# Splitting the small dense layers into three products, and moving them later in the turn

**Profiler page.** The page is one execution under the profiler, slowest core; times in us unless marked ns, Lnnn a source line. Parts: engine busy times, 40 slices in busy tenths (PEclk is TensorE's granted clock), DMA queues, the critical chain, the costliest instruction groups (busy, mean ns, idle before and its releaser), DMA issues.

```text
span 630.7 us, 7427 instructions
## 1 busy us (share of the span) xinstructions
PE 605.3 (96%) x2662; PEld 481.6 (76%) x2662; DVE 473.7 (75%) x748; ACT 284.1 (45%) x380; POOL 4.7 (1%) x13
## 2 busy tenths in 40 slices
PE   6999989999999999999999999999999999999982
PEld 4887778778867887788778868887788878887861
DVE  5999779768857975785568555766489577899984
ACT  5654434534252244223522262225233474687873
POOL 0000000000000000000000000000000000000000
PEclk8999999999999999999999999999999999999997
DMA  8966744643533454334424433344355656899940
GB/s 310 367 224 213 226 137 145 200 142 114 183 136 114 135 168 133 134 125 142 133 102 133 134 133 116 119 134 135 100 167 169 216 171 236 293 342 341 391 177 33
DMA packets 32853, 112.30 MB, mean 178 GB/s; under 512 B 3952, under 2 KB 4592, under 8 KB 32816
## 3 DMA queue, kind: packets, MB, share of 16 engines
q1 hardware_dynamic: 31968, 109.73, 51.5%
q0 software_dynamic: 560, 1.84, 0.7%
q10 hardware_dynamic: 288, 0.26, 0.2%
HBM read 109.71 MB, written 2.10 MB: 177 GB/s over the span
## 4 chain that ended last, share of the span: by engine, by line
PE 87%; DVE 7%; ACT 3%; issue 2%; DMA 1%; SPq 0%; ACTq 0%; DVEq 0%
PE sum L634 21%; PE sum L636 20%; PE sum L635 20%; PE mlp L649 7%; PE ah L634 5%; PE ah L636 5%; PE ah L635 5%; PE mix L658 2%; DVE x_lo L412 2%; DVE a_lo L412 1%; ACT a_hi L288 1%; PE mix L641 1%; DVE rowacc L429 1%; DMA part<-x 1%; PE sum L715 1%
## 5 line engine op out<-in xcount | busy, mean ns | idle before, releaser
L288 ACT ACTIVATE a_hi<-raw 128x1024 fp32r<-128x1024 f32 x151 | 158.1, 1057 | 263.3 <-PE ah L636 148.6
L412 DVE TENSOR_TENSOR a_lo<-raw,a_hi 128x1024 fp32r<-128x1024 f32 x151 | 183.8, 1222 | 120.1 <-ACT a_hi L288 119.5
L634 PE MATMUL sum<-a_hi,x_hi 128*128 128x512 f32 x512 | 211.1, 412 | 3.6 <-DVE a_lo L412 3.6
L636 PE MATMUL sum<-a_hi,x_lo 128*128 128x512 f32 x512 | 200.7, 392 | 0.0
L635 PE MATMUL sum<-a_lo,x_hi 128*128 128x512 f32 x512 | 200.4, 391 | 0.0
L429 DVE TENSOR_TENSOR rowacc<-rowacc,raw 128x1024 f32<-128x1024 f32 x120 | 146.2, 1218 | 0.1
L634 PEld LDWEIGHTS sum<-a_hi,x_hi 128*128 128x128 f32 x512 | 96.9, 189 | 29.2 <-issue 9.1
L635 PEld LDWEIGHTS sum<-a_lo,x_hi 128*128 128x128 f32 x512 | 97.0, 189 | 24.2 <-issue 5.0
L636 PEld LDWEIGHTS sum<-a_hi,x_lo 128*128 128x128 f32 x512 | 96.8, 189 | 21.1
L412 DVE TENSOR_TENSOR x_lo<-raw,x_hi 128x1024 fp32r<-128x1024 f32 x48 | 57.3, 1218 | 12.8 <-ACT x_hi L288 12.7
L288 ACT ACTIVATE x_hi<-raw 128x1024 fp32r<-128x1024 f32 x48 | 47.8, 1056 | 8.1 <-PE ah L636 7.1
(11 more groups left out here) (73 smaller groups left out, 419.3 us busy)
## 6 DMA issues: line engine op xcount, KB each, us to landing
raw<-adj SPq DMA_DIRECT2D x199, 512.0 KB, 3.4
res<-x SPq DMA_DIRECT2D x7, 256.0 KB, 7.5
part<-x SPq DMA_DIRECT2D x7, 256.0 KB, 7.7
out<-res POOLq DMA_DIRECT2D x7, 256.0 KB, 5.3
wts<-weights SPq DMA_DIRECT2D x1, 576.0 KB, 4.8
raw<-adj SPq DMA_DIRECT2D x2, 256.0 KB, 3.6
out<-res SPq DMA_DIRECT2D x1, 256.0 KB, 2.0
res<-x ACTq DMA_DIRECT2D x1, 128.0 KB, 3.4
```

Source lines behind the costliest of these rows:

```text
L288: nc.scalar.activation(hi[:, c], slot(n), ACT.Copy).then_inc(s_hi, 1)
L412: nc.vector.tensor_tensor(lo[:, c], slot(n), hi[:, c].bitcast(F32), ALU.subtract).then_inc(s_lo, 1)
L634: nc.tensor.matmul(acc[:, :], w_hi[:, wc], hi[:, ac], start=first, stop=False)
L636: return nc.tensor.matmul(acc[:, :], w_lo[:, wc], hi[:, ac], start=False, stop=last)
```

**Old kernel.**

| | before |
|---|---|
| median of 3 runs | 633.71 us (632.84 to 633.77) |
| the profiled execution | 632.56 us, span 630.7 us |
| PE busy | 605.3 us (96%) |
| DVE busy | 473.7 us (75%) |
| ACT busy | 284.1 us (45%) |
| DMA | 112.30 MB, mean 178 GB/s |
| chain that ended last, by engine | PE 87%, DVE 7%, ACT 3%, issue 2% |
| `mlp` products, line 649 | 7% of the span on that chain |
| float32 `mlp` records | x96, mean 591 ns, two records to a product |

**Reference program.**

```
def cxin(x, a, eps, W, b):
    ax = a @ x
    h = ax + (1.0 + eps[0]) * ax
    for i in range(3):
        h = relu(h @ W[i].T + b[i])
    return h
merged = concatenate((cxin(x, adj, eps1, W1, b1), cxin(x2, adj, eps2, W2, b2)), axis=1)
x = layernorm(x + merged @ Wm.T + bm)
d = sum(adj, axis=1) ** (-0.5)
x = layernorm(x + relu((d[:, None] * adj * d[None, :]) @ x @ W))
```

**Change tried.** For blocks 0 to 6, each layer's float32 product is replaced by three products on split operands. The weights are split once at the end of turn 0. ScalarE writes the scaled sums directly as the high part, and for layers 0 and 1 it writes the relu's output twice, as the high part and in float32; VectorE makes the low part, either from the PSUM bank (`sums_low`) or from the float32 copy (`hidden_low`). The last block keeps the float32 product (`last_layer`). The layers, the degree and the merge stand at later halves of the turn, and VectorE's and ScalarE's steps that go with them at later units. To make room in the on-chip memory, the raw ring has seven slots, `rowsum` lies in `part`, and the split hidden tiles lie in blocks 6 and 7 of `hs_hi` and `hs_lo`.

```diff
@@ -20,7 +20,7 @@
 LN_EPS = 1e-5
 ORDER = list(range(NB))
 
-RAW_SLOTS = 8
+RAW_SLOTS = 7
 SPLIT_SLOTS = 4
 PAIRS = NB // 2
 
@@ -80,7 +80,11 @@
 B_LAYER = [[3 * br + l for l in range(LAYERS)] for br in range(2)]
 
 WARM = 3
-HID_STEPS = 2 * (LAYERS + 1)
+
+
+HID_STEPS = 2 + 4 * (LAYERS - 1) + 2
+HID_LAST = 2 * (LAYERS + 1)
+HID_LO_STEPS = 2 * LAYERS
 MLP_STEPS = 2 * LAYERS
 ACC_STEPS = UPB + 1
 LN_STEPS = 6
@@ -112,9 +116,10 @@
         a_hi = sb("a_hi", [P, SPLIT_SLOTS * UNIT], F32R)
         a_lo = sb("a_lo", [P, SPLIT_SLOTS * UNIT], F32R)
         rowacc = sb("rowacc", [P, UNIT])
-        rowsum = sb("rowsum", [P, BLOCK])
         hid = [sb(f"hid{br}", [P, BLOCK]) for br in range(2)]
         wts = sb("wts", [P, 9 * D])
+        w_hi = sb("w_hi", [P, 2 * LAYERS * D], F32R)
+        w_lo = sb("w_lo", [P, 2 * LAYERS * D], F32R)
         bias = sb("bias", [P, 6])
         gain = sb("gain", [P, 2])
         bm_all = sb("bm_all", [P, D])
@@ -126,6 +131,12 @@
         shift = [sb(f"shift{q}", [P, JT]) for q in range(2)]
         root = [sb(f"root{q}", [P, 3 * JT]) for q in range(2)]
         dcur = sb("dcur", [P, JT])
+
+
+        rowsum = part[:, 0:BLOCK]
+
+        hid_hi = [hs_hi[:, (6 + br) * BLOCK:(7 + br) * BLOCK] for br in range(2)]
+        hid_lo = [hs_lo[:, (6 + br) * BLOCK:(7 + br) * BLOCK] for br in range(2)]
 
         sum_bank = [[bank(f"sum{par}{br}") for br in range(2)] for par in range(2)]
         ah_bank = bank("ah")
@@ -148,6 +159,9 @@
         s_used = sem("split_slots_free")
         s_acc = sem("rowacc_step")
         s_hid = sem("hidden_ready")
+        s_hid_lo = sem("hidden_low_ready")
+        s_w_hi = sem("weights_high_ready")
+        s_w_lo = sem("weights_low_ready")
         s_mlp = sem("layer_done")
         s_deg = sem("degree_done")
         s_dinv = sem("dinv_ready")
@@ -293,16 +307,23 @@
             def high2(m):
                 high(AT2[m], free2(m), split2(m))
 
+            def split_weights():
+                act.wait_ge(s_w, 64)
+                nc.scalar.activation(w_hi[:, :], wts[:, 0:2 * LAYERS * D], ACT.Copy).then_inc(s_w_hi, 1)
+
             def sums_out(m):
                 act.wait_ge(s_used, (m + 1) * UPB)
                 for br in range(2):
-                    nc.scalar.activation(hid[br][:, :], sum_bank[m % 2][br][:, :], ACT.Identity,
-                                         scale=gain[:, br:br + 1]).then_inc(s_hid, 1)
+                    nc.scalar.activation(hid_hi[br] if m < NB - 1 else hid[br][:, :], sum_bank[m % 2][br][:, :],
+                                         ACT.Identity, scale=gain[:, br:br + 1]).then_inc(s_hid, 1)
 
             def relus(m, l):
                 for br in range(2):
                     act.wait_ge(s_mlp, m * MLP_STEPS + (2 * l + br + 1))
                     c = B_LAYER[br][l]
+                    if m < NB - 1 and l < LAYERS - 1:
+                        nc.scalar.activation(hid_hi[br], mlp_bank[br][:, :], ACT.Relu,
+                                             bias=bias[:, c:c + 1]).then_inc(s_hid, 1)
                     nc.scalar.activation(hid[br][:, :], mlp_bank[br][:, :], ACT.Relu,
                                          bias=bias[:, c:c + 1]).then_inc(s_hid, 1)
 
@@ -333,6 +354,7 @@
                         if v + 2 < 2 * NB:
                             x_high(v + 2)
                         if v == UPB - 1:
+                            split_weights()
                             act.wait_ge(s_gain, 1)
                         continue
                     if v == 3:
@@ -341,13 +363,13 @@
                             save_part(g - 1)
                     if v == 4:
                         relus(g - 1, 0)
-                    if v == 5:
+                    if v == 6:
                         relus(g - 1, 1)
-                    if v == 6:
+                    if v == 8:
                         relus(g - 1, 2)
-                    if v == 9:
+                    if v == 10:
                         square_root((g - 1) * 2)
-                    if v == 11:
+                    if v == 13:
                         square_root((g - 1) * 2 + 1)
 
             for m in range(PRE, STEPS2):
@@ -429,7 +451,7 @@
                     nc.vector.tensor_tensor(rowacc[:, :], rowacc[:, :], slot(AT1[k]), ALU.add).then_inc(s_acc, 1)
                 if v == UPB - 1:
                     dve.wait_ge(s_acc, acc_count(k))
-                    nc.vector.tensor_tensor(rowsum[:, :], rowacc[:, 0:BLOCK], rowacc[:, BLOCK:UNIT],
+                    nc.vector.tensor_tensor(rowsum, rowacc[:, 0:BLOCK], rowacc[:, BLOCK:UNIT],
                                             ALU.add).then_inc(s_acc, 1)
 
             value = [root[q][:, 0:JT] for q in range(2)]
@@ -451,6 +473,24 @@
                 dve.wait_ge(s_root[q], base + 3)
                 nc.vector.scalar_tensor_tensor(out=r, in0=fix[q], scalar=1.5, in1=r,
                                                op0=ALU.add, op1=ALU.mult).then_inc(done, 1)
+
+            def split_weights():
+                dve.wait_ge(s_w_hi, 1)
+                nc.vector.tensor_tensor(w_lo[:, :], wts[:, 0:2 * LAYERS * D], w_hi[:, :].bitcast(F32),
+                                        ALU.subtract).then_inc(s_w_lo, 1)
+
+            def sums_low(m):
+                for br in range(2):
+                    dve.wait_ge(s_hid, m * HID_STEPS + br + 1)
+                    nc.vector.scalar_tensor_tensor(out=hid_lo[br], in0=sum_bank[m % 2][br][:, :],
+                                                   scalar=gain[:, br:br + 1], in1=hid_hi[br].bitcast(F32),
+                                                   op0=ALU.mult, op1=ALU.subtract).then_inc(s_hid_lo, 1)
+
+            def hidden_low(m, l):
+                for br in range(2):
+                    dve.wait_ge(s_hid, m * HID_STEPS + 2 + 4 * l + 2 * br + 2)
+                    nc.vector.tensor_tensor(hid_lo[br], hid[br][:, :], hid_hi[br].bitcast(F32),
+                                            ALU.subtract).then_inc(s_hid_lo, 1)
 
             def degree_value(m):
                 dve.wait_ge(s_deg, m + 1)
@@ -542,23 +582,29 @@
                             dve.wait_ge(s_w, 32)
                             nc.vector.tensor_scalar(gain[:, :], gain[:, :], 1.0, 1.0, ALU.add, ALU.add)\
                               .then_inc(s_gain, 1)
+                        if v == UPB - 1:
+                            split_weights()
                         continue
-                    if v == 7:
+                    if v == 3:
+                        sums_low(g - 1)
+                    if v == 4:
+                        hidden_low(g - 1, 0)
+                    if v == 6:
+                        hidden_low(g - 1, 1)
+                    if v == 8:
                         add_bm(g - 1)
-                    if v == 8:
+                    if v == 9:
                         degree_value(g - 1)
-                    if v == 9:
+                    if v == 10:
                         degree(g - 1)
-                    if v == 10:
+                    if v == 12:
                         h_add(g - 1)
                         statistics(rows(g - 1), s_ln, (g - 1) * LN_STEPS)
-                    if v == 11:
                         moments(s_ln, (g - 1) * LN_STEPS)
-                    if v == 12:
+                    if v == 13:
                         invert(rstd[0][:, :], (g - 1) * 2 + 1)
                         newton(rstd[0][:, :], s_ln, (g - 1) * 2 + 1)
                         h_normalise(g - 1)
-                    if v == 13:
                         h_high(g - 1)
                         h_low(g - 1)
 
@@ -644,13 +690,23 @@
 
             def layer(m, l):
                 for br in range(2):
-                    pe.wait_ge(s_hid, m * HID_STEPS + (2 * l + br + 1))
+                    c = slice(W_LAYER[br][l], W_LAYER[br][l] + D)
+                    pe.wait_ge(s_hid, m * HID_STEPS + (br + 1 if l == 0 else 2 + 4 * (l - 1) + 2 * br + 2))
+                    nc.tensor.matmul(mlp_bank[br][:, :], w_hi[:, c], hid_hi[br], start=True, stop=False)
+                    nc.tensor.matmul(mlp_bank[br][:, :], w_lo[:, c], hid_hi[br], start=False, stop=False)
+                    pe.wait_ge(s_hid_lo, m * HID_LO_STEPS + 2 * l + br + 1)
+                    nc.tensor.matmul(mlp_bank[br][:, :], w_hi[:, c], hid_lo[br], start=False, stop=True)\
+                      .then_inc(s_mlp, 1)
+
+            def last_layer(l):
+                for br in range(2):
+                    pe.wait_ge(s_hid, (NB - 1) * HID_STEPS + (2 * l + br + 1))
                     c = W_LAYER[br][l]
                     nc.tensor.matmul(mlp_bank[br][:, :], wts[:, c:c + D], hid[br][:, :],
                                      start=True, stop=True).then_inc(s_mlp, 1)
 
             def merge(m):
-                pe.wait_ge(s_hid, (m + 1) * HID_STEPS)
+                pe.wait_ge(s_hid, m * HID_STEPS + (HID_STEPS if m < NB - 1 else HID_LAST))
 
                 pe.wait_ge(s_root[0], 2 * m * ROOT_STEPS + 1)
```

(17 more changed lines are left out.)

**After the run.** Faster: a run takes 0.58% less time than it did.

| | before | after |
|---|---|---|
| median of 8 runs | 632.88 us (632.31 to 634.79) | 629.54 us (627.68 to 630.38) |
| after over before | | 0.9942 (0.9928 to 0.9956) |
| span of the profiled execution | 630.7 us | 628.2 us |

What follows compares the result with a forecast made beforehand. TensorE was taken to bound the kernel, busy for 605.3 of 630.7 us. Gains of 14.9 us less costs of 10.7 us gave a net gain of 4.2 us and a forecast of 629.5 us, range 625 to 635.

Steps and rivals of the forecast that it cites:

- Split products: In the layers, six split products take 1.37 us against 1.75; saves 0.38 us in each of 21 layers, 8.1 us.
- The later merge: In the merge, TensorE's 6.8 us of waiting for the degree's copy on VectorE should all go.
- Layer 0's wait in turns 2 to 7: At layer 0, TensorE waits for VectorE's low part: 1.7 us in turn 2, 1.0 us each in turns 3 to 7.
- Turn 1: At layer 0 of turn 1, VectorE still catches up on row sums; cost estimated at 3 us.
- Seven raw slots and the piled norm: Another 1 us may go to seven raw slots in turn 0 and the norm on v=12 and 13 in turn 1.
- The way to the other side: VectorE falls behind, layers 1, 2 and last units wait: 1 us more in seven turns, about 637 us; slower 0.14.

**Why the prediction came out right, and which of its terms were off.**

**The main cause.** A turn is TensorE's work on one block of rows, measured here from the start of one layer 0 to the next; a half is one of its 32 steps of 512 columns. The change holds two gains and one new wait. The later degree and merge, alone, took the kernel from 632.5 to 623.9 us. The split products, put where the change puts layer 0, gave most of that back: 629.5 us. TensorE reaches layer 0 two halves into the turn, and VectorE makes the low part of the sums only behind the low part and the row sum of the turn's fourth unit (v=3), so TensorE stops in each of seven turns, 10.9 us in the trace of after. With layer 0 two halves later, and nothing else changed, the kernel took 617.65 us. The forecast had this structure: two gains, and a wait for the low part in every turn. Its hit to 0.04 us is luck, twice over. Its terms were off and balanced out, as shown below. And its gain was 4.2 us where 3.3 us was measured: 629.5 us comes out of it from 633.7 us, the median of the three runs of before that were known then. From the median of eight runs, 632.9 us, the same gain gives 628.7 us.

**Split products: forecast 8.1 us, measured 8.5.** The forecast had 1.15 us per turn from three layers of two products. With layer 0 two halves later, so that nothing waits, a turn is 1.22 us shorter than with the later merge alone (55.79 us against 57.02 in turn 2), times seven. The forecast's two float32 products took 1.75 us and the six that replaced them 1.37. The Trainium skill, page "FP8 and Floating Point Precision", section "TensorE Precision Notes", says that a true float32 product is four passes through the array; the trace fits that, since 1.75 us over eight passes is 0.219 us, close to the 0.2275 us of one split product. Three passes in place of four is all that is saved, a quarter of a small part of the time.

**The later merge: forecast 6.8 us, measured 8.2 in the turns and 8.6 in the medians.** The mechanism held. The size was taken from the recorded waits alone. A stop costs more than the recorded wait: with degree and merge moved, and nothing else, turns 2 to 5 were each 1.36 us shorter for a wait of 1.10.

**Layer 0's wait in turns 2 to 7: forecast 1.7 and five times 1.0, recorded 1.70 and five times about 1.17, true cost 2.0 and five times 1.49.** The wait itself was worked out from VectorE's order: the low part of the unit, its row sum, then the low part of the sums. That was right, and close; the forecast's own figures for turns 3 to 7 give 1.06 us, which it took as 1.0. Moving the low parts ahead of the row sum took 1.12 to 1.18 us off each of turns 2 to 7, just the step of 1.14 that VectorE no longer had in front. What the forecast missed is again the cost of the stop, about 0.3 us each (59.99 us against 58.51 in turn 3, 62.74 against 61.24 in turn 4, for a wait of 1.17). The lines of turn 4 show most of it. The product behind the wait started 1.55 us after the one in front of it (234.78 and 236.33), and products in a stream start 0.23 us apart, so it was 1.32 us late. Only 1.16 us are recorded as a wait, since the profile lets a product last 0.39 us and counts from that modelled end. The next product started 0.33 us later and not 0.23, and those behind it 0.23 to 0.24 apart.

**Turn 1: forecast 3 us, cost 6.2 us in the trace of after.** It is the worst-sized term. Turn 1 of after is 4.19 us longer than with the later merge alone although it saves the 1.22 us, which makes 5.4 us, and just ahead of it layer 0 started 0.84 us late (0.69 of them recorded as a wait for the high part). The largest part is that VectorE was further behind than thought. It began the turn's fourth unit at 59.77 us, and TensorE had been ready for layer 0 at 57.40, so it was 2.37 us behind. In the three traces of kernels with eight raw slots it was 0.24 to 0.25 us behind at this place, in the four with seven slots 1.26 to 2.54 us: the shorter ring had ScalarE wait 8.2 us for loads up to there. In the trace of the kernel after with eight slots the wait was 2.17 us and not 3.36, and turn 1 cost 4.1 us. And the clock fell. This is the window of after behind the wait (us; busy time and instructions of PE, PEld, DVE, ACT, POOL, granted clock, DMA share, GB/s):

```profile
58.00:63.00 5.00, 1.40 (x5) 0.82 (x6) 4.96 (x7) 1.89 (x4) 0.00 (x0) 1.00 0.64 226
63.00:67.00 4.00, 4.00 (x13) 3.13 (x12) 3.97 (x5) 2.26 (x4) 0.00 (x0) 0.57 0.52 177
```

TensorE had stood still for 0.69 and then 3.36 us, and its granted clock was 0.57 in the four us behind; products started 0.43 us apart for seven products, the lower level of 1.2 GHz, and then 0.23 us apart again. That is seven times 0.2 us, about 1.4 us. The forecast did not have it. The Trainium skill, page "TensorE: Matmul & The Clock Gate", section "Wait — 56ns, not 53.3ns?", gives 426.7 ns between starts of 512 columns at the lower level and 215.7 at the higher. The first agrees with this trace (0.43 us); at the higher level the trace has 227 ns, and its number was used.

**Seven raw slots and the piled norm: forecast 1 us, measured nothing in the medians.** The kernel before with seven slots took 1.0009 times its time (0.9998 to 1.0021). ScalarE waited 9.0 us for loads in turn 0, and not at all before, which TensorE did not feel, since ScalarE works up to four units ahead. The kernel after with eight slots took 629.65 us, as much as with seven; its trace shows the ring in turn 1, as said above, and why the time does not stays open. With the degree, the merge and the norm moved and the layers left alone, TensorE had no gap from 60 to 480 us.

**The way to the other side did not happen.** It was that VectorE's added work, 3.7 us per turn, would delay layers 1 and 2 as well, for 637 us. VectorE's busy time rose from 473.7 to 501.1 us, but after layer 0 TensorE waited for it at no layer.

**The sum, as the traces have it.** Gains of 8.2 and 8.5 us against costs in the turns of 5.4 (turn 1), 2.0 and 5 x 1.49 = 7.4 leave 1.9 us, and the turns of after do sum to 443.1 us where those of before sum to 445.0. Turn 0 ended 0.74 us sooner: TensorE was ready for layer 0 1.58 us sooner, mostly because it ran on the lower clock for 14 products at the start before and for 8 after, and lost 0.84 us again waiting for the high part. Together 2.6 us, which is the difference of the two spans (2.5). That early start is chance: TensorE's program in turn 0 is the same in the kernel before and in the one with the later merge alone, and it started layer 0 at 58.98 us in one trace and at 57.82 in the other.

So by these traces the forecast's two gains were together 1.8 us too low (14.9 for 16.7), and its costs 5 us too low (10.7 for 15.7, the 0.84 us with them). The median difference, 3.3 us, is 2.3 more than the 1.0 us that they leave. VectorE's distance behind TensorE in turn 1 moved by 1.3 us among the traces with seven slots, and the cost of that turn moves with it, so the median execution may well pay less there than the traced one. The kernel after has one trace only, so this is not shown.

**What to carry to other kernels.**

When an operand of an engine that never stops is moved to a new producer, find the producer's place in its own program and count all that stands ahead of it; a gain on the busy engine is given back if the new operand comes one step late. Test the places of the moved steps by themselves: here the part of the change that looked like housekeeping was worth 8.6 us, and two halves of distance were worth 12 us more than the place chosen. Price a stop by the starts of the products around it, or by the length of the turn, and not by its recorded wait alone. Look at the clock behind the longest one. And where an engine still catches up behind the start, read how far behind it is from several traces, and again for the shorter ring: with seven slots VectorE's distance moved between 1.3 and 2.5 us here, with eight it was 0.25.

**What the runs showed of the hardware that was not expected.**

- A stop of TensorE inside a stream of 512-column products costs about 0.3 us beyond the recorded wait: 1.49 us for 1.17, and 1.36 us for 1.10 at the merge. About 0.16 us of it is how the wait is counted (from a modelled end 0.39 us behind a start, where the next product could start after 0.23), and 0.1 us is the first product behind it, which the next follows after 0.33 to 0.34 us. With an operand that was some 0.2 us late, so little that no wait was recorded, the turn still was 0.32 to 0.36 us longer (58.87 us against 58.51).
- A stop in turn 1 of 2.17, 2.38 or 3.36 us at layer 0 was followed by products at the lower clock in each of those three traces; stops of 1.70 and 1.73 us were not. Length alone does not decide it: the stop of 2.36 us at the merge of turn 1, in the traces of before and of before with seven slots, was followed by products 0.23 us apart, at a granted clock of 1.00. What differs is not shown. In the kernel with low parts first, the products behind a wait of 2.38 us were slow from the second one on, and the granted clock from 63 to 67 us was 0.63. With layer 0 later, it was 1.00 there.
